# Phi loaded behind the image rows, its norms taken from a turned copy, the finest level's weights merged, and a new order of work up to the routing

### What is the reference?

```python
def _level(x, idx, W, b, p, gp):            # p = 1, 2, 4
    ...                                      # patches, gathered along a Hilbert curve
    t = t[:, idx].reshape(Bsz, h * h // gp, gp * p * p * C)
    return t @ W.T + b
outs = [outs[0]] + [_interp_linear(o, n_tokens) for o in outs[1:]]
y = jnp.concatenate(outs, axis=-1) @ Wf.T + bf          # tokens of the image
h = concatenate([y, txt]);  xn = layernorm(h)
q, k, v = split(xn @ W_attn + b_attn)                   # 12 heads of 16
h = h + (where(causal, relu(q @ k.T / 4), 0) @ v)
xn = l2norm(layernorm(h));  phin = scale * phi / max(||phi||, 1e-12)   # norm over the 192 rows
logits = xn @ phin                                      # 32 experts x 32 slots
d_w = softmax(logits over slots);  c_w = softmax(logits over experts and slots)
h = h + c_w @ experts(d_w.T @ xn)
...                                                     # second attention and a ternary FFN
```

### What was edited?

Phi itself and a second, turned copy of it (columns on partitions, 192 rows in the free direction) are loaded after the gathers of the first image tile have landed, instead of right after the tokenizer's weights. ScalarE squares the turned copy in place, and VectorE sums it along the free direction; TensorE's products with ones go. The finest level's weights are merged on the chip once, W0 times its third of Wf, and the bias b0 times the same third is added to bf, so that "own" goes and "fuse" works from the gathered rows. The high part of the attention weights is cast by ScalarE instead of VectorE. Image tile 0 is split into two groups of two batches, as image tile 1 already was. The list of steps ahead of the routing is laid out anew; the second tile's softmax (exps 1, weigh 1) moves ahead of the routing's loop, and the statistics of batches 2 and 3 move into it.

```diff
-GROUPS = ((2, 0, NB), (0, 0, NB), (1, 0, 2), (1, 2, NB))
+GROUPS = ((2, 0, NB), (0, 0, 2), (0, 2, NB), (1, 0, 2), (1, 2, NB))
...
-        ("gather", 2, 0, 2), ("stats0", 0), ("gather", 1, 0, 2), ("rows", 2), ("rstd0", 0), ("gather", 1, 2, 8),
-        ("norm0", 0), ("split_wa",), ("rows_turn", 2), ("turn0", 0), ("rows_out", 2), ("level", 2), ("turn0_h", 0),
-        ("turn0_l", 0), ("gather", 0, 0, 25), ("phi_squares",), ("rows", 1), ("qkv", 0, 1), ("level_out", 2),
...
-        ("fuse_out", 1, 0), ("stats0", 1), ("phi_sums",), ("mask", 2, 2, 2), ("rstd0", 1), ("gather", 0, 25, 32),
-        ("mix", 2, 2, 0), ("phi_floor",), ("norm0", 1), ("phi_root",), ("mix", 1, 2, 0), ("turn0", 1),
...
+        ("gather", 2, 0, 2), ("gather", 1, 0, 1), ("stats0", 0), ("wa_high",), ("rstd0", 0), ("gather", 1, 1, 8),
+        ("norm0", 0), ("split_wa",), ("turn0", 0), ("turn0_h", 0), ("turn0_l", 0), ("gather", 0, 0, 22), ("rows", 2),
+        ("qkv", 0, 1), ("rows_turn", 2), ("qkv", 0, 0), ("rows_out", 2), ("qkv_out", 0, 1), ("level", 2), ("bias0",),
+        ("qkv", 0, 2), ("level_out", 2), ("merge",), ("merge_out",), ("rows", 1), ("keys_out", 0), ("bias_out",),
...
+        ("blend_out", 1, 1), ("fine", 0), ("blend_out", 0, 1), ("mix", 1, 2, 0), ("fine_out", 0), ("fuse", 0, 0),
+        ("mix_out", 1, 2, 0), ("join", 1, 2, 0), ("fuse_out", 0, 0), ("fuse", 1, 0), ("stats0", 1),
+        ("fuse_out", 1, 0), ("join_out", 1, 2, 0), ("rstd0", 1), ("stats0", 2), ("phi_squares",),
+        ("gather", 0, 22, 23), ("norm0", 1), ("rstd0", 2), ("phi_sums",), ("turn0", 1), ("gather", 0, 23, 32),
+        ("turn0_h", 1), ("norm0", 2), ("phi_root",), ("turn0_l", 1), ("turn0", 2), ("v", 1), ("phi_factor",),
+        ("turn0_h", 2), ("qkv", 1, 2), ("turn0_l", 2), ("qkv", 1, 1), ("keys_out", 1), ("qkv", 2, 1),
+        ("qkv_out", 1, 1), ("qkv", 1, 0), ("v_out", 1), ("qkv", 2, 2), ("regroup", 1, 0), ("v", 2), ("keys_out", 2),
+        ("qkv_out", 2, 1), ("phi_spread",), ("v_out", 2), ("qkv_out", 1, 0), ("phi_norm",), ("pair", 1, 0, 0),
+        ("regroup", 1, 1), ("fine", 1), ("mask", 1, 0, 0), ("qkv", 2, 0), ("phi_scale",), ("fine_out", 1),
...
+        ("mix_out", 3, 2, 1), ("join", 3, 2, 1), ("join_out", 3, 1, 0), ("exps", 1), ("join_out", 3, 2, 1),
+        ("weigh", 1)]
...
+        if u in (1, 5):
+            moe += [("stats", 1, 2 + u // 4), ("rstd", 1, 2 + u // 4)]
...
-            sp.dma_start(phi_s, chunked(phi_in)).then_inc(phi_in_s, 16)
-            sp.dma_start(scale_c[:, :], scale_in.partition_broadcast(P)).then_inc(phi_in_s, 16)
-            sp.dma_start(causal[:, :, :], causal_in).then_inc(mask_in, 16)
+            sp.dma_start(causal[:, :, :], causal_in).then_inc(mask_in, 16)
+
+            for k, n in enumerate((EARLY, GP - EARLY)):
+                sp.wait_ge(gathered[0][0][k], 16 * n)
+            sp.dma_start(phi_t, phi_turned).then_inc(phi_t_in, 16)
+            sp.dma_start(scale_c[:, :], scale_in.partition_broadcast(P)).then_inc(phi_t_in, 16)
+            sp.dma_start(phi_s, chunked(phi_in)).then_inc(phi_in_s, 16)
...
+            def do_wa_high():
+                act.wait_ge(wa_in, 16)
+                act.copy(wa_h, wa_s).then_inc(wa_high, 1)
...
             def do_phi_squares():
-                act.wait_ge(phi_in_s, 32)
-                act.activation(sq, phi_s, ACT.Square).then_inc(phi_sq, 1)
+                act.wait_ge(phi_t_in, 32)
+                act.activation(phi_t, phi_t, ACT.Square).then_inc(phi_sq, 1)
...
+            def do_phi_sums():                       # VectorE
+                dve.wait_ge(phi_sq, 1)
+                link(dve.tensor_reduce(ss[:, :], phi_t, AX.X, ALU.add))
+                settle()
+                dve.tensor_scalar(ss[:, :], ss[:, :], L2_EPS * L2_EPS, None, ALU.max).then_inc(phi_ss, 1)
...
-            def do_phi_sums():                       # TensorE
-                pe.wait_ge(cleared, 2)
-                pe.wait_ge(phi_sq, 1)
-                p = refill(pe, ("phi", 0))
-                for k in range(KC):
-                    mm = accumulate(p[:, k:k + 1], [(sq[0:n, c, P * k:P * k + P], ones[0:n, 0:1])
-                                                    for c, n in enumerate((P, DR))])
-                filled(mm, ("phi", 0))
...
-            def do_own(v):
-                await_drain(pe, ("f0", v))
-                p = refill(pe, ("o0", v))
-                filled(pe.matmul(p[0:64, :], w0_s, f0[:, v, :], start=True, stop=True), ("o0", v))
+            def do_merge():
+                pe.wait_ge(tok_in, 16 * 7)
+                pe.wait_ge(b0_ready, 1)
+                for v, (lhsT, rows) in enumerate(((w0_s, 48), (b0, P))):
+                    p = refill(pe, ("w0f", v))
+                    filled(pe.matmul(p[0:rows, 0:D], lhsT, wf_s[:, 0, :], start=True, stop=True), ("w0f", v))
...
             def do_fuse(k, v):
...
-                    mm = pe.matmul(p[:, D * i:D * i + D], o0[:, v, 2 * k + i, :], wf_s[:, 0, :], start=True, stop=True)
+                    b = 2 * k + i
+                    mm = pe.matmul(p[:, D * i:D * i + D], f0[:, v, P * b:P * b + P], w0f, start=True, stop=True)
```

More of the change, by code:

```diff
@@ L77, in steps @@
-        ("mask", 1, 2, 2), ("pair", 3, 2, 2), ("level_out", 1), ("fold", 1), ("mask", 3, 2, 2), ("pair", 0, 2, 2),
[L78 to L81, removed]
@@ L87, in steps @@
[L87 to L91, removed]
@@ L107, in steps @@
[L107 to L111, removed]
@@ new lines, in steps @@
+        ("fold_out", 1), ("mask", 0, 2, 2), ("pair", 2, 2, 2), ("fold", 2), ("mask", 2, 2, 2), ("mix", 0, 2, 0),
+        ("fold_out", 2), ("mix", 3, 2, 0), ("mix_out", 0, 2, 0), ("regroup", 0, 0), ("blend", 1, 0),
+        ("mix_out", 3, 2, 0), ("mix", 2, 2, 0), ("blend_out", 1, 0), ("join", 3, 2, 0), ("mix_out", 2, 2, 0),
+        ("blend", 0, 0), ("join_out", 3, 2, 0), ("join", 2, 2, 0), ("blend_out", 0, 0), ("join", 0, 2, 0),
+        ("join_out", 2, 2, 0), ("blend", 1, 1), ("join_out", 0, 2, 0), ("blend", 0, 1), ("regroup", 0, 1),
@@ new lines, in steps @@
+        ("turn0_h", 2), ("qkv", 1, 2), ("turn0_l", 2), ("qkv", 1, 1), ("keys_out", 1), ("qkv", 2, 1),
+        ("qkv_out", 1, 1), ("qkv", 1, 0), ("v_out", 1), ("qkv", 2, 2), ("regroup", 1, 0), ("v", 2), ("keys_out", 2),
+        ("qkv_out", 2, 1), ("phi_spread",), ("v_out", 2), ("qkv_out", 1, 0), ("phi_norm",), ("pair", 1, 0, 0),
+        ("regroup", 1, 1), ("fine", 1), ("mask", 1, 0, 0), ("qkv", 2, 0), ("phi_scale",), ("fine_out", 1),
+        ("qkv_out", 2, 0), ("fuse", 0, 1), ("pair", 0, 0, 2), ("fuse_out", 0, 1), ("stats0", 3), ("pair", 2, 0, 0),
@@ new lines, in steps @@
+        ("relu", 0, 0, 2), ("mix", 1, 0, 0), ("mask", 2, 0, 0), ("rstd0", 3), ("pair", 3, 0, 0), ("mix_out", 1, 0, 0),
+        ("phi_high",), ("join", 1, 0, 0), ("norm0", 3), ("mix", 2, 0, 0), ("join_out", 1, 0, 0), ("mask", 3, 0, 0),
+        ("turn0", 3), ("mix_out", 2, 0, 0), ("phi_low",), ("fuse", 1, 1), ("turn0_h", 3), ("join", 2, 0, 0),
+        ("turn0_l", 3), ("pair", 0, 0, 0), ("join_out", 2, 0, 0), ("qkv", 3, 1), ("fuse_out", 1, 1), ("qkv", 3, 2),
+        ("mask", 0, 0, 0), ("qkv_out", 3, 1), ("qkv", 3, 0), ("mix", 3, 0, 0), ("keys_out", 3), ("v", 3),
@@ new lines, in steps @@
+        ("qkv_out", 3, 0), ("stats0", 4), ("mix_out", 3, 0, 0), ("pair", 0, 1, 2), ("join", 3, 0, 0), ("v_out", 3),
+        ("relu", 0, 1, 2), ("rstd0", 4), ("mix", 0, 0, 0), ("join_out", 3, 0, 0), ("pair", 0, 0, 1), ("norm0", 4),
+        ("mix_out", 0, 0, 0), ("turn0", 4), ("floor", 0, 0, 1), ("join", 0, 0, 0), ("turn0_h", 4), ("mix", 0, 2, 1),
+        ("turn0_l", 4), ("pair", 1, 1, 2), ("mix_out", 0, 2, 1), ("join_out", 0, 0, 0), ("v", 4), ("relu", 1, 1, 2),
+        ("join", 0, 2, 1), ("v_out", 4), ("pair", 0, 1, 1), ("join_out", 0, 2, 1), ("pair", 1, 0, 2),
@@ new lines, in steps @@
+        ("mask", 0, 1, 1), ("qkv", 4, 1), ("qkv", 4, 0), ("qkv_out", 4, 1), ("qkv", 4, 2), ("floor", 1, 0, 2),
+        ("mix", 0, 1, 0), ("qkv_out", 4, 0), ("keys_out", 4), ("pair", 1, 1, 1), ("mix_out", 0, 1, 0),
+        ("pair", 1, 0, 1), ("mask", 1, 1, 1), ("join", 0, 1, 0), ("relu", 1, 0, 1), ("mix", 1, 2, 1),
+        ("join_out", 0, 1, 0), ("stats", 1, 0), ("pair", 2, 0, 1), ("mix_out", 1, 2, 1), ("pair", 2, 1, 1),
+        ("relu", 2, 0, 1), ("rstd", 1, 0), ("mix", 1, 1, 0), ("mask", 2, 1, 1), ("pair", 3, 0, 1),
@@ new lines, in steps @@
+        ("mix_out", 1, 1, 0), ("norm", 1, 0), ("pair", 3, 1, 1), ("relu", 3, 0, 1), ("turn", 1, 0, 0),
+        ("mask", 3, 1, 1), ("join", 1, 1, 0), ("join", 1, 2, 1), ("turn_h", 1, 0, 0), ("turn", 1, 0, 1),
+        ("mix", 2, 1, 0), ("turn_h", 1, 0, 1), ("turn_l", 1, 0, 0), ("join_out", 1, 2, 1), ("join_out", 1, 1, 0),
+        ("pair", 2, 1, 2), ("mix_out", 2, 1, 0), ("turn_l", 1, 0, 1), ("stats", 1, 1), ("pair", 2, 0, 2),
+        ("relu", 2, 1, 2), ("join", 2, 1, 0), ("join_out", 2, 1, 0), ("logits", 0), ("rstd", 1, 1), ("relu", 2, 0, 2),
@@ L116, in steps @@
```

(115 more changed lines are left out.)

32 lines of the change are left out of this document (2 added, 30 removed).

### Where does the old version spend its time?

How to read it: one execution, slowest core, us unless ns; L and a number is a source line. 1 busy time by engine, 2 the same in 40 slices (tenths; PEclk the granted TensorE clock), 3 DMA queues, 4 the chain that set the end, 5 groups by cost and what they waited for, 6 DMA issues and landing times.

```text
span 444.0 us, 9732 instructions
## 1 busy us (share of the span) xinstructions
PE 417.4 (94%) x3660; PEld 354.7 (80%) x3660; DVE 263.8 (59%) x665; ACT 208.4 (47%) x477; POOL 159.2 (36%) x166
## 2 busy tenths in 40 slices
PE   0879998999999999999999999999999999999997
PEld 0666967887756556558999999999999999999996
DVE  2356647857887788773454234323344167799994
ACT  1713147557626564655444435354351014658671
POOL 6777765000266675770000000000000012358883
PEclk9989598999999999999999999999999999999999
DMA  7910100400000000072787878777760000000011
GB/s 187 275 22 6 7 2 13 205 3 4 3 0 1 1 2 0 0 284 99 246 317 259 298 246 298 242 291 266 269 214 0 1 1 1 0 3 1 1 53 55
DMA packets 13545, 46.35 MB, mean 104 GB/s; under 512 B 3953, under 2 KB 8225, under 8 KB 9409
## 3 DMA queue, kind: packets, MB, share of 16 engines
q1 hardware_dynamic: 12128, 45.19, 29.5%
q0 software_dynamic: 1376, 0.59, 1.2%
HBM read 44.59 MB, written 1.18 MB: 103 GB/s over the span
## 4 chain that ended last, share of the span: by engine, by line
PE 70%; DVE 11%; POOL 8%; issue 4%; DMA 3%; ACT 2%; POOLq 0%; SPq 0%; DVEq 0%; ACTq 0%
PE ps L1305 19%; PE ps L1579 14%; PE ps L1563 9%; PE ps L1597 7%; PE ps L1569 5%; POOL g L613 5%; PE ps L1492 4%; PE ps L1473 3%; PE ps L1529 3%; DMA ew<-in_ew 2%; DVE xn L1071 1%; PE ps L1535 1%; PE ps L1546 1%; DVE hid_h L1270 1%; DVE att L1114 1%
## 5 line engine op out<-in xcount | busy, mean ns | idle before, releaser
L1206 DVE TENSOR_TENSOR eok<-ps,eb_s 32x192 f32<-32x192 f32 (+1 forms) x128 | 45.3, 354 | 84.5 <-PE ps L1579 83.0
L841 ACT ACTIVATE hT<-ps,eb_s 128x128 f32<-128x128 f32 x192 | 52.8, 376 | 53.9 <-PE ps L1569 53.8
L1579 PE MATMUL ps<-ew,hT 128*128 128x192 f32 x384 | 70.7, 334 | 0.7 <-ACT hT L841 0.7
L1579 PEld LDWEIGHTS ps<-ew,hT 128*128 128x128 f32 x384 | 61.5, 190 | 4.6 <-ACT hT L841 0.9
L681 POOL MEMSET q_l<- 64x768 f32 x1 | 0.7, 732 | 144.3 <-DVE eok L1206 144.3
L1563 PE MATMUL ps<-slotsT,ew 128*128 128x128 f32 x384 | 48.5, 276 | 0.5 <-DMA ew<-in_ew 0.3
L1563 PEld LDWEIGHTS ps<-slotsT,ew 128*128 128x128 f32 x384 | 46.8, 192 | 1.2 <-DMA ew<-in_ew 0.6
L613 POOL DMA_INDIRECT g<-in_x,idx_s x42 | 41.4, 985 | 14.0 <-issue 11.6
L649 POOL TENSOR_TENSOR dw<-ex,sm 128x512 f32<-128x512 f32 x24 | 24.7, 1049 | 27.6 <-DVE sm L1178 27.6
L627 POOL TENSOR_TENSOR rstd<-veps,mhalf 128x3 f32<-128x3 f32 x12 | 10.4, 864 | 64.9 <-DVE veps L1062 36.9
L1597 PE MATMUL ps<-eok,cwT 128*128 128x192 f32 x192 | 31.9, 326 | 0.0
(11 more groups left out here) (219 smaller groups left out, 918.3 us busy)
## 6 DMA issues: line engine op xcount, KB each, us to landing
ew<-in_ew SPq DMA_DIRECT2D x32, 1152.0 KB, 5.2
phi_s<-in_phi SPq DMA_DIRECT2D x1, 1024.0 KB, 6.7
out_tokens<-y_out SPq DMA_DIRECT2D x3, 288.0 KB, 2.2
eb_s<-in_eb SPq DMA_DIRECT2D x4, 192.0 KB, 7.7
fw_s<-in_fw SPq DMA_DIRECT2D x1, 768.0 KB, 10.0
g<-in_x,idx_s POOLq DMA_INDIRECT x42, 2.4
wa_s<-in_wa SPq DMA_DIRECT2D x1, 576.0 KB, 4.0
wq_s<-in_wq SPq DMA_DIRECT2D x1, 576.0 KB, 7.1
```

The lines of the kernel that those rows point to most:

```text
L841: inst = act.activation(hT[:, j % 2, P * m:P * m + P], ps[2 * (j % 2) + m // 3][:, P * (m % 3):P * (m % 3) + P], ACT.Gelu, bias=eb1_s[:, b ...
L1206: inst = dve.tensor_tensor(eok[NS * j:NS * j + NS, bass.ds(it, 1), b, :].rearrange("p k d -> p (k d)"), ps[4 + j % 2][NS * b:NS * b + NS, ...
L1579: mm = pe.matmul(ps[4 + e % 2][:, 0:D], hT[:, e % 2, P * m:P * m + P], ew2_s[e % RING][:, m, :], start=(m == 0), stop=(m == NC - 1))
```

### What were the times without the change?

| | before |
|---|---|
| time, median of 3 (us) | 447.66 (446.8 to 455.53) |
| profiled execution: time / span (us) | 445.93 / 444.0 |
| TensorE busy | 417.4 us, 94% |
| VectorE / ScalarE / GpSimd busy | 263.8 / 208.4 / 159.2 us |
| mean granted TensorE clock | 0.981 |
| DMA | 46.35 MB, mean 104 GB/s |

### What happened to the run time?

New time over old: 0.9898, so faster.

| | before | after |
|---|---|---|
| time, median (us) | 447.23 | 442.19 (441.48 to 443.40) |
| ratio to before | | 0.9898, 95% interval 0.9858 to 0.9939 |
| span of the profiled execution (us) | 444.0 | 439.3 |
| rows of image tile 1 turned, from (us) | 62.53 | 62.12 |
| first slots product of the routing, from | 124.15 | 117.31 |

The account below looks back on a forecast made before the run. GpSimd's gathers were taken to bound the kernel up to about 38.6 us, then TensorE up to the routing at 124 us. Gains of 5.5, 2.5 and 1.5 us summed to 9.5 us, giving 438 us, range 432 to 445.

Parts of the forecast that it names:

- about 5.5 us around the turn of image tile 1's rows: Up to the turn near 62 us: gain left by the removed sums and own product after two waits of some 3 us.
- 2.5 us from an idle stretch near 68 us and the half clock behind it: Behind tile 1's turn: TensorE's idle 1.65 us from 68 to 70 us and the half clock behind it go, 2.5 us.
- 1.5 us from the second tile's softmax moved ahead of the routing: At the routing: the earlier second softmax was to give about 1.5 us.
- removing TensorE's sums of Phi's squares doesn't bring back their 7.2 us: At 44.46 us on the chain: 32 one-column records, 7.2 us, go; not all returns, as they covered tile 0's norm wait.
- the norm of image tile 0: Near 45 us, after six gathers instead of nine: the norm comes and TensorE waits some 3 us for it.
- The forecast's second wait: Near 60 us: the second image tile's last gather lands, its rows again ending a TensorE wait of some 3 us.
- loads behind image tile 0's rows would slow tile 1's gathers: Slow case: Phi's moved loads slow these gathers, new idling halves the clock, 451 us; chance 0.05 of slower by over 2%.

### Why was the prediction wrong?

The forecast was 438 us, from 9.5 us of gain: about 5.5 us around the turn of image tile 1's rows, 2.5 us from an idle stretch near 68 us and the half clock behind it, and 1.5 us from the second tile's softmax moved ahead of the routing. The time, 442.19 us, lay inside the range, but the gain was only half of the forecast: about 3.7, 3.1 and -2.2 us of these three terms, read from one profiled execution before and one after.

- **The step that failed: the routing would gain 1.5 us from the earlier softmax.** It lost 2.2 us (74.70 to 76.88 us). TensorE had not waited for that softmax: between the first two slots products TensorE was busy for 6.91 of 7.36 us before and for 6.99 of 7.44 us after, and its one wait there, 0.45 us, was in both kernels for turned rows and not for the softmax. Along with the softmax the change moved something else: the statistics of batches 2 and 3 went from the end of the attention into the routing's loop. There those of batch 2 take 1.9 us on VectorE between the sums of one softmax and the maxima of the next, and the slots products that need the latter come 8.01 us behind the ones ahead of them, against 6.34 us before, with TensorE idle for 1.14 us; just before, VectorE idles for 4.16 us in which they would fit. With the statistics put back ahead of the loop the routing took 75.0 us in both kernels that had this edit, and 76.9 us in the changed kernel and the three variants of it that had it not. With GpSimd's scaling of Phi held behind the copy of tile 1's rows besides, the kernel took 438.98 us (0.9832 of before, 0.9807 to 0.9857, against 0.9898 for the change itself). Even there the routing was 0.3 us longer than before (one profile each), so the earlier softmax itself never gave the 1.5 us.

- **Right in its direction: removing TensorE's sums of Phi's squares doesn't bring back their 7.2 us.** With these sums cut to an eighth in the old order the kernel took 1.0034 of its time (0.9997 to 1.0071); TensorE waited 2.86 and 2.05 us in the place of the sums, and 1.39 us for a copy of image tile 1's last rows that was held up. In the changed kernel the freed time turned into waiting: TensorE's busy time from 37 to 52 us fell from 14.54 to 9.12 us, and it waited 3.9 us for the norm of image tile 0, where the forecast had 3. The forecast's second wait, 3 us for image tile 1's rows "as they do near 62 us now", stands in neither kernel. The rows were copied by 61.90 us before and by 61.31 us after, and TensorE was at other work until it turned them at 62.53 and 62.12 us; after the change that work ran at a granted clock of 0.50 until near 57 us.

- **The gain itself, 6.8 us up to the first slots product, where about 8 us were forecast.** It shows almost only behind the turn of tile 1's rows: from there to the first slots product 61.62 us became 55.19. TensorE is idle 1.3 us less there (3.5 to 2.2 us) and busy 5.15 us less. The mean granted clock, 0.97 before and 1.00 after, is worth about 1.85 us of this (3% of 61.62 us, an estimate); with the idle time that makes 3.1 us, where the forecast had 2.5. The second half of the finest level's own product, gone now, took 1.07 us. The rest, some 2.2 us, is a remainder that no run measures; projections done ahead fit it, for right behind the turn the kernel before ran ten products of 512 columns, 2.5 us, and the kernel after five of 256 columns, 0.6 us. Of the 5.5 us forecast around tile 1's rows (the forecast doesn't give its working) these last two items and the 0.4 us ahead of the turn make up 3.7.

- **Missed: on which side the place of Phi's loads costs.** The forecast feared that loads behind image tile 0's rows would slow tile 1's gathers. They didn't: those were still issued every 1.26 us, and the last rows were copied 1.4 us after the last issue ended, in both kernels. The old place is the one that shows a cost. There the loads ran beside the middle level's gathers, whose rows were copied at 24.6 us before and at 19.05 us after. With both loads moved back in the changed kernel these rows came at 24.79 us and the first slots product 1.8 us later in the one profile. The times bear out about 1 us: five of the ten executions took 442.39 to 443.42 us, against 441.48 to 443.40 us for the changed kernel; the other five took 447.59 to 449.41 us at a lower mean clock, and why stays open. The ratio is 0.9965 (0.9909 to 1.0021), against 0.9898 (0.9858 to 0.9939).

The main cause of the measured 4.7 us is therefore the stretch from the turn of image tile 1's rows to the routing, 61.62 us before and 55.19 us after, in which TensorE has less to do, waits less and keeps its full clock. It shows in the two traces. That the new order does this, by bringing work forward to where TensorE stood waiting for gathers, is argued from them: no run takes the order, the sums that are gone and the merged weights apart. What cut the gain to half of the forecast is chiefly the routing: 1.9 us went to the statistics in its loop, as the two runs with them put back show, and the 1.5 us expected of the softmax had no wait to come from. Another 1.8 us are missing around tile 1's rows.

### What carries over to other kernels?

A long operation on the critical engine may stand where that engine would have to wait anyway; before counting its time as gain, find what the next step on that engine waits for, and when that comes. When a new order moves a step, read what the engine that takes it does just before its new place and just after; a step of 1.9 us that fits into idle time in one place is on the chain in another. And where one run shows an operation at ten times its usual length, look at what the engines beside it had just begun.

### What did the runs show of the hardware?

VectorE's copy of 48 elements from SBUF to SBUF takes 0.19 us, but 1.96 to 3.42 us in the four runs in which GpSimd had begun one of its products of 1,024 elements (2.35 us each) before it: 2.33 us where it began 0.05 us behind the product, 1.96 us where 0.48 us, 3.42 us where 1.33 us and 3.28 us where 1.42 us. It ended with GpSimd's first product in two of these (59.74 to 62.07 and 59.94 to 61.90 us) and only with the second, right behind it, in the other two (60.97 to 64.39 and 60.95 to 64.23 us). With the product made to wait for the copy, it took 0.19 us again, in both runs with that edit. The Trainium skill, "SBUF — State Buffer", section "Who interferes with whom", says that a copy on VectorE can run in modes that use both SBUF port pairs, one of which belongs to GpSimd too, and that then whichever of the two engines begins second is blocked until the other is done. The traces agree as to the first product; no run here shows why two copies waited for the second as well.

TensorE's granted clock fell to 0.50, the lower of its two levels (1.2 GHz for 2.4), behind idle stretches: in the kernel after it was 0.50 from 40 to 57 us, behind 1.96 us of idling up to 39.47 us and through waits of 2.55 and 1.36 us; in the run with the statistics alone put back from 64 to 70 us, behind 2.48 us of idling. In the kernel before it fell to 0.51 at 46 us without such a stretch, while TensorE ran the 32 products of one column from 44.39 to 51.59 us. Nine spare products in the waits kept it at 1.00 until 62 us. With GpSimd's products out of the copy's way as well, the median time was 442.42 us against 442.19 without either.
